# Moves of the dot products split in halves, and layer 1 of the later blocks one round sooner

## The edit

In rounds, VectorE moved three quads of each batch's products and ScalarE one (two and two in the last two batches); now both move two throughout. Layer 1 of blocks 1 and 2 begins behind the first half of the products of rounds 8 and 12, where it began ahead of those of rounds 9 and 13, and its halves are laid out anew. The ReLU, layer 2 and layer 3 of block 1 come a round sooner.

```diff
-LAST_QUADS = range(2), range(2, QUADS)
+DVE_QUADS, ACT_QUADS = range(2), range(2, QUADS)
...
-LEAD_LAYER1 = {5: (0, [0]), 6: (0, [3]), 7: (0, [6]), 9: (1, [0]), 10: (1, [3]), 11: (1, [6]), 13: (2, [0, 1]),
-               14: (2, [4, 5])}
-TRAIL_LAYER1 = {5: (0, [1, 2]), 6: (0, [4, 5]), 7: (0, [7]), 9: (1, [1, 2]), 10: (1, [4, 5]), 11: (1, [7]),
-                13: (2, [2, 3]), 14: (2, [6, 7])}
-RELU1_IN = {7: 0, 11: 1, 14: 2}
-LAYER2_IN = {8: 0, 12: 1}
-LAYER3_IN = {9: 0, 13: 1}
+LEAD_LAYER1 = {5: (0, [0]), 6: (0, [3]), 7: (0, [6]), 9: (1, [2, 3]), 10: (1, [6]), 13: (2, [2, 3]), 14: (2, [6])}
+TRAIL_LAYER1 = {5: (0, [1, 2]), 6: (0, [4, 5]), 7: (0, [7]), 8: (1, [0, 1]), 9: (1, [4, 5]), 10: (1, [7]),
+                12: (2, [0, 1]), 13: (2, [4, 5]), 14: (2, [7])}
+RELU1_IN = {7: 0, 10: 1, 14: 2}
+LAYER2_IN = {8: 0, 11: 1}
+LAYER3_IN = {9: 0, 12: 1}
...
-        def dve_quads(n):
-
-            return range(3) if n < NM - 2 else LAST_QUADS[0]
-
-        def act_quads(n):
-            return range(len(dve_quads(n)), QUADS)
-
...
-                for s in dve_quads(n):
+                for s in DVE_QUADS:
...
-                for s in act_quads(n):
+                for s in ACT_QUADS:
```

## The computation

```python
e = jnp.stack([tbl_0[ids[:, 0]], ..., tbl_31[ids[:, 31]]], axis=1)   # [512, 32, 256]
iu, ju = jnp.triu_indices(32, k=1)
z = jnp.einsum('bnd,bmd->bnm', e, e)[:, iu, ju]                      # [512, 496]
h = jnp.concatenate([z, dense_ctx], axis=1)                         # [512, 512]
h = jnp.maximum(h @ W_top1 + b_top1, 0.0)                            # [512, 512]
h = jnp.maximum(h @ W_top2 + b_top2, 0.0)                            # [512, 256]
y = h @ W_top3                                                       # [512, 1]
```

## Baseline

| | |
|---|---|
| time, median of 3 | 163.34 us (163.18 to 165.18) |
| profiled execution, its own time | 163.79 us |
| its span in the profile | 162.0 us |
| TensorE matmuls, busy in the span | 153.6 us (95%) |
| VectorE busy | 95.4 us (59%) |
| ScalarE busy | 77.1 us (48%) |
| GpSimd busy | 104.2 us (64%) |
| granted TensorE clock | 1.00 |
| TensorE busy from 60 to 162 us | 96.55 of 102 us |
| eight matmuls of layer 1 (one half), at 90.50 us | 1.06 us |
| VectorE busy from 60 to 70, and from 70 to 80 us | 9.58 and 9.58 us |

### One profiled run, no edit

The page is one execution under the profiler, slowest core; times in us unless marked ns, Lnnn a source line. Parts: engine busy times, 40 slices in busy tenths (PEclk is TensorE's granted clock), DMA queues, the critical chain, the costliest instruction groups (busy, mean ns, idle before and its releaser), DMA issues.

```text
span 162.0 us, 4925 instructions
## 1 busy us (share of the span) xinstructions
PE 153.6 (95%) x2038; PEld 136.5 (84%) x2038; DVE 95.4 (59%) x311; ACT 77.1 (48%) x189; POOL 104.2 (64%) x110
## 2 busy tenths in 40 slices
PE   6799999999999999999999999899899999998994
PEld 6688888888889888888999899689698899997973
DVE  0599966841399099999770757618077525253410
ACT  3357489294996646534042554513426404161421
POOL 1577777777778777777777777777777777400000
PEclk9999999999999999999999999999999999999999
DMA  4999978878898977685433343333333433300000
GB/s 117 296 341 368 329 245 231 234 216 249 222 295 276 341 240 229 180 237 208 114 114 102 97 118 111 102 100 109 114 107 101 107 113 111 97 6 2 4 4 1
DMA packets 12720, 26.69 MB, mean 165 GB/s; under 512 B 2901, under 2 KB 3609, under 8 KB 12698
## 3 DMA queue, kind: packets, MB, share of 16 engines
q0 software_dynamic: 4992, 13.64, 29.3%
q1 hardware_dynamic: 7562, 12.47, 23.9%
q10 hardware_dynamic: 144, 0.26, 0.8%
HBM read 26.36 MB, written 0.00 MB: 163 GB/s over the span
## 4 chain that ended last, share of the span: by engine, by line
PE 63%; POOL 15%; DMA 8%; issue 6%; DVE 3%; ACT 3%; SPq 0%
PE bank L563 23%; PE bank L612 13%; PE xt_ps L583 9%; POOL rows L351 8%; PE bank L619 8%; POOL late_rows L351 6%; PE bank L646 5%; DMA w_sb<-w 4%; DMA small_sb<-small_tables 3%; PE bank L672 2%; DMA late_rows<-table,row_ids 2%; DVE low L376 2%; ACT kept L458 1%; DVE one_hot L371 1%; PE xt_ps L672 1%
## 5 line engine op out<-in xcount | busy, mean ns | idle before, releaser
L351 POOL DMA_INDIRECT rows<-table,row_ids x72 | 73.3, 1018 | 25.2 <-issue 21.3
L399 DVE COPY pairs<-bank 32x64 f32<-32x64 f32 (+1 forms) x184 | 39.5, 215 | 5.4 <-PE bank L612 3.0
L463 ACT COPY xt<-xt_ps 128x512 f32<-128x512 f32 (+1 forms) x43 | 21.9, 554 | 42.5 <-PE xt_ps L583 42.4
L612 PE MATMUL bank<-xt 128*64 128x64 f32 x1024 | 36.2, 225 | 1.0 <-ACT xt L463 1.0
L612 PEld LDWEIGHTS bank<-xt 128*64 128x64 f32 x1024 | 32.3, 138 | 5.0 <-ACT xt L463 1.4
L351 POOL DMA_INDIRECT late_rows<-table,row_ids x32 | 30.2, 945 | 9.8 <-issue 9.8
L563 PE MATMUL bank<-one_hot,high 128*128 128x512 f32 (+1 forms) x128 | 29.1, 348 | 1.2 <-ACT high L450 1.1
L382 DVE COPY xt<-xt_ps 128x512 f32<-128x512 f32 (+1 forms) x14 | 9.2, 654 | 34.2 <-PE xt_ps L583 34.1
L563 PE MATMUL bank<-one_hot,low 128*128 128x512 f32 (+1 forms) x128 | 27.8, 339 | 0.2
L371 DVE TENSOR_SCALAR one_hot<-small_ids_sb,first_sb 128x512 fp32r<-128x512 int32 (+1 forms) x64 | 24.5, 421 | 4.5 <-PE bank L563 4.3
L619 PE MATMUL bank<-pairs,w_sb 128*128 128x128 f32 x192 | 25.1, 281 | 0.2 <-DMA w_sb<-w 0.2
(11 more groups left out here) (37 smaller groups left out, 61.4 us busy)
## 6 DMA issues: line engine op xcount, KB each, us to landing
small_sb<-small_tables SPq DMA_DIRECT2D x32, 256.0 KB, 4.7
w_sb<-w SPq DMA_DIRECT2D x8, 256.0 KB
rows<-table,row_ids POOLq DMA_INDIRECT x72, 4.1
small_ids_sb<-small_ids SPq DMA_DIRECT2D x3, 256.0 KB, 6.4
small_ids_sb<-small_ids SPq DMA_DIRECT2D x4, 128.0 KB, 4.6
w_sb<-w SPq DMA_DIRECT2D x1, 512.0 KB, 7.2
late_rows<-table,row_ids POOLq DMA_INDIRECT x32, 2.8
small_ids_sb<-small_ids ACTq DMA_DIRECT2D x1, 256.0 KB, 3.7
```

The costliest lines, as they stand in the source:

```text
L351: nc.gpsimd.indirect_dma_start(to, None, table, bass.IndirectOffsetOnAxis(ap=row_ids[:, i:i + 1], axis=0)).then_inc(landed, 16)
L399: done = nc.vector.tensor_copy(to, source)
L463: nc.scalar.copy(*fill_parts(f)).then_inc(xt_act, 1)
L612: done = nc.tensor.matmul(dots_ps[n % 2][quads, g, :], x, x, start=(c == 0), stop=(c == DC - 1))
```

## Forecast, written ahead of the run

TensorE was taken to bound the kernel where the change acts, busy 96.55 of 102 us. 163.3 us, minus 1.3 us of filled waits, plus a new wait of 0.5 us, gave 162.5 us, between 161.6 and 163.8.

## Measured

The edit saved 1.3% of the run time.

The changed kernel took 161.47 us (median of 10 runs, 160.94 to 163.53), the kernel before beside it 163.96 us (10 runs). The ratio is 0.9874, with a 95% interval from 0.9831 to 0.9917: 1.4 to 2.8 us faster. Timed again later beside the kernel before, it took 162.20 us against 163.34 us, ratio 0.9949 (0.9913 to 0.9985). The change is a gain of about one per cent; its size is less sure than its sign. The ratios leave out executions over 1.5% above the fastest of the same kernel, so they are not the quotients of the medians.

The account below looks back on a forecast made before the run.

Parts of the forecast that it names:

- both waits should be filled with work: minus 1.3 us: TensorE's transposes before 140 us: moved layer 1 and 2 work fills two waits on gathered rows, 0.6 and 0.7 us.
- The new wait: Round 12, before the third block's layer 1: ScalarE needs 3.5 us against TensorE's 3.0 us, so 0.5 us of waiting.
- In round 8 nothing is waited for: Round 8, before layer 1: layer 2, near 1.8 us, stands before the same point, so TensorE has no new wait.
- VectorE's relief is off the path: VectorE's fall from twelve to eight copies, 1.7 us, in a round was claimed not to affect the kernel's time.
- The way to the other side: ScalarE, with 0.8 us more every round, copies transposes late, 0.3 us in each of seven or so rounds: 164.5 us.
- the pace: GpSimd was said to issue gathers at a fixed pace until about 140 us, not hurried by the change.

## Afterwards

### Why the prediction was right or wrong

The prediction gave 162.5 us, 0.8 us less than before, as a fall of 1.3 us in waits on gathers and a new wait of 0.5 us. The kernel took 161.47 us, 0.13 us below the range given (161.6 to 163.8 us), and 162.20 us when it was timed again, inside it. The direction was right; the measured gain is 2.1 us in the first timing, 0.8 us in the second and 1.4 us in the two traces that can be compared best.

**The main cause.** In the kernel before, the gathered rows that round 10 transposes last land at a time that GpSimd's pace sets, and TensorE waits 0.73 us for them. The change takes two halves of layer 1 (2.08 us) from behind that point, at the price of a new wait of 0.84 us. In two executions whose 84th gather was issued at nearly the same time (114.08 us in the kernel before, 114.16 us in the changed one), both left round 10 at the same time (117.17 and 117.22 us), and the spans were 162.0 and 160.6 us. The time behind fell from 44.8 to 43.4 us. With the moves split half and half and nothing else changed the time behind was 44.5 us and the ratio 0.9986 (0.9940 to 1.0033). With the new order and the old split it was 42.6 us in one execution and 43.8 us in another, in which a gather came 0.75 us late, and the ratios were 0.9941 (0.9894 to 0.9988) and 0.9970 (0.9932 to 1.0008).

**Where the moved 2.08 us went.** The kernel before had only 1.32 us of waits on gathers ahead of that point (0.59 us in round 8, 0.73 us in round 10). In the changed kernel of the same pair 0.56 us of them were left, so 0.76 us was filled. Most of the rest was covered by a lead: TensorE began round 7's layer 1 at 89.44 us where the kernel before began at 90.50 us, after being level at 60.5 us. With the new order and the old split there was no wait on a gather in rounds 7 to 10 in either execution, and TensorE left round 10 3.53 and 3.28 us behind the 84th gather's issue, where the pair has 3.09 and 3.06 us. There TensorE came after the gather, not before it. So the split, worth nothing measurable by itself, helps the new order to reach the gather in time, and costs it 0.6 us of wait in round 12 (0.84 against 0.21 us). That the two nearly cancel is an estimate from these traces. It agrees with the equal medians of 162.20 us for the two kernels, but a difference of a few tenths either way isn't excluded.

**The step that failed: "both waits should be filled with work: minus 1.3 us".** Adding up removed waits was the wrong sum. The waits of 0.59 us in round 8 and 0.73 us in round 10 are both set by gathers, and the first of them only moves TensorE's arrival at the second. The second wasn't filled: it was still 0.17 us in one execution of the changed kernel (with 0.40 us in round 7) and 0.56 us in another. That the forecast of 0.8 us less still lies at the edge of the measured 0.8 to 2.1 us is partly luck. What counts is the work left behind the later one. There two halves of layer 1 went away (0.99 and 1.09 us from their starts to those of the next operations, 2.08 us) and the new wait took 0.84 us: 2.08 - 0.84 = 1.24 us, where the trace has 1.36 us (44.83 - 43.47). The last 0.1 us lies in the tail (from 142.68 and 140.79 us to the end, 19.3 and 19.2 us).

**The new wait was right in kind and short in size.** It was put at 3.5 us of ScalarE's work against 3.0 us of TensorE's, so 0.5 us; it measured 0.84 us. From the end of batch 11's products (120.49 us) it was 1.87 us until ScalarE, its copies of transposes done, began to move products, and 1.70 us for eight copies, and TensorE could start 0.11 us later: 3.68 us. TensorE's own work was 2.84 us. So half of the miss of 0.34 us is ScalarE's and half TensorE's. With this one batch moved three to one, ScalarE made four copies and the wait fell to 0.21 us, which shows whose it was.

**"In round 8 nothing is waited for" held, by the split.** The changed kernel has no wait ahead of layer 1 there. With the old split and the new order VectorE's twelve copies (2.73 us) made TensorE wait 0.56 us. That is what the split is for in this order.

**"VectorE's relief is off the path" held in the total and not in its reason.** The kernel before stood 0.44 us ahead of the products of batch 4. The profile gave ScalarE's copy of transposes as the releaser, but batch 4's own transposes had been copied rounds earlier. VectorE's last move of batch 2 ended at 69.06 us, and TensorE went on at 69.2 us. In all five traces with half of the moves on either engine this wait is gone; in all three with three quads on VectorE it is there, with 0.43 to 0.49 us. So the relief did free TensorE. With the split alone the gathers took it back; in the changed kernel it became part of the lead that the moved work used up.

**The way to the other side didn't come.** It had ScalarE, with more copies in every round, copy transposes late, 0.3 us in each of some seven rounds. From 60 us on TensorE waited for ScalarE's copies of transposes once in the changed kernel, 0.56 us in the tail, and the kernel before has the same wait there.

**Not explained by the change: part of the first measured 2.1 us.** The traces give 1.4 us. The two timings, 0.9874 and 0.9949, lie on either side of 0.9914, which is 1.4 of 163.34 us. In eight executions, of six kernels, the first look-up started between 5.59 and 6.87 us and the 84th gather was issued between 112.15 and 114.16 us; the changed kernel alone has 113.32 and 114.16 us. A spread of this kind is as large as the change.

### What to carry to other kernels

Where a producer with a pace of its own ends a wait, don't add up the waits that an edit removes: find the last wait that the producer still ends, and count the work that stands behind it. Work can be moved ahead of that wait for nothing only as far as there are waits to fill (here 1.32 us for 2.08 us of work), and the rest has to be gained elsewhere. Compare traces from such a common point on, and not by their spans, if the start and the producer's pace wander by as much as the change is worth. Work that is moved earlier also shortens the time that its own producers have; look at the engine that carries both their copies and others' (here ScalarE, 3.68 us against 2.84 us), and shift the share for that batch alone.

### What the runs showed of the hardware

GpSimd issued a gather of 128 rows mostly every 1.25 us (0.95 us and 0.30 us between two), some took 1.0 to 1.2 us and a few up to 1.9 us, most of them before 80 us, and not the same ones in each execution. So the pace was not as fixed as the prediction took it to be. Those over 1.15 us account for most of the spread of 2 us in the 84th gather. The timeline of the kernel before, and VectorE's beside it:

```profile
48.13 1.09 POOL L351 DMA_INDIRECT rows<-table,row_ids  x1 [0.30 <-issue]
49.52 1.89 POOL L351 DMA_INDIRECT rows<-table,row_ids  x1 [0.30 <-issue]
51.72 1.08 POOL L351 DMA_INDIRECT rows<-table,row_ids  x1 [0.30 <-issue]
```

```profile
49.71 0.69 DVE L376 TENSOR_TENSOR low<-small_sb,high 128x512 fp32r<-128x512 f32 x1
50.31 0.29 DVE L390 COPY xt<-kept 128x256 f32<-128x256 f32 x1
50.51 0.61 DVE L371 TENSOR_SCALAR one_hot<-small_ids_sb,first_sb 128x256 fp32r<-128x256 int32 x2
51.03 0.69 DVE L376 TENSOR_TENSOR low<-small_sb,high 128x512 fp32r<-128x512 f32 x1
```

The 1.89 us issue ran beside an unbroken row of VectorE's operations from SBUF to SBUF. The Trainium skill, in "SBUF — State Buffer", section "SBUF: two separate sides", says that GpSimd can't write the descriptors of its DMAs while VectorE runs an operation in a mode that takes the pair of ports that both share. The trace doesn't decide it: VectorE's row is as unbroken beside the issues before and behind it, which took 1.09 and 1.08 us. No run here tested it, and the cause of the long issues is left open.
